# Four fused layers on one core: norms of the prologue on VectorE, weights staged between the passes, an end without GpSimd, spare TensorE products

**Profile.** The page is one execution under the profiler, slowest core; times in us unless marked ns, Lnnn a source line. Parts: engine busy times, 40 slices in busy tenths (PEclk is TensorE's granted clock), DMA queues, the critical chain, the costliest instruction groups (busy, mean ns, idle before and its releaser), DMA issues.

```text
span 2716.7 us, 46503 instructions
## 1 busy us (share of the span) xinstructions
PE 2471.0 (91%) x14115; PEld 1215.3 (45%) x14203; DVE 2004.5 (74%) x3845; ACT 1153.1 (42%) x2197; POOL 1211.4 (45%) x1024
## 2 busy tenths in 40 slices
PE   3699999999999999939999999999999999999982
PEld 1354545454545454514444444444444444444430
DVE  5585858585767676777868778779687886786877
ACT  2475757585757575732323222223232232332221
POOL 3554646454646464625334253243342433333526
PEclk7899999999999999969999999999999999999996
DMA  3444444444545444353222222132222321332222
GB/s 130 149 145 154 141 156 149 158 153 143 163 139 163 138 156 145 103 199 132 86 86 89 97 94 93 58 132 86 92 89 89 103 97 66 111 112 78 89 70 73
DMA packets 155668, 319.38 MB, mean 118 GB/s; under 512 B 17714, under 2 KB 23474, under 8 KB 155458
## 3 DMA queue, kind: packets, MB, share of 16 engines
q1 hardware_dynamic: 145666, 299.13, 33.6%
q10 hardware_dynamic: 9792, 17.83, 1.8%
HBM read 298.85 MB, written 17.86 MB: 117 GB/s over the span
## 4 chain that ended last, share of the span: by engine, by line
PE 40%; issue 7%; DVE 4%; POOL 4%; ACT 1%; DMA 0%; SPq 0%; DVEq 0%; POOLq 0%; ACTq 0%
PE ffn_bank L1337 13%; PE ffn_bank L1339 13%; PE ffn_bank L1338 12%; PE ffn_bank L1330 2%; POOL prod L1258 1%; POOL f L1248 1%; POOL x L1276 1%; PE ffn_bank L1396 1%; PE ffn_bank L1346 1%; ACT g L1458 0%; DVE tmp L1539 0%; DVE g2T_hi L1630 0%; DVE tmp L1579 0%; DMA b<-in_b 0%; DVE g2T_lo L1631 0%
## 5 line engine op out<-in xcount | busy, mean ns | idle before, releaser
L946 DVE CUSTOM_DVE_ANT_0 tiles<-bank,bias 128x512 f32<-128x512 f32 x512 | 324.1, 687 | 139.9 <-PE bank L595 125.4
L760 ACT ACTIVATE tiles<-tiles,nmax 128x512 f32<-128x512 f32 x512 | 363.4, 713 | 56.5 <-DVE nmax L946 56.4
L495 POOL TENSOR_TENSOR bias<-bias,mask_add 128x1024 f32<-128x1024 f32 x128 | 272.0, 2135 | 223.9 <-DMA bias<-in_bias 214.4
L618 PE MATMUL bank<-ident,tiles 128*128 128x128 f32 x2048 | 306.3, 285 | 39.4 <-ACT v L726 17.7
L618 PEld LDWEIGHTS bank<-ident,tiles 128*128 128x128 f32 x2048 | 227.9, 143 | 198.7 <-issue 81.6
L1630 DVE CAST g2T_hi<-g 128x512 f16<-128x512 f32 x256 | 189.7, 741 | 156.5 <-ACT g L1458 151.6
L1631 DVE TENSOR_TENSOR g2T_lo<-g,g2T_hi 128x512 f16<-128x512 f32 x256 | 271.1, 1059 | 8.8
L1458 ACT ACTIVATE g<-ffn_bank,bi 128x512 f32<-128x512 f32 x128 | 88.0, 687 | 362.2 <-PE ffn_bank L1339 331.9
L1258 POOL TENSOR_TENSOR prod<-grid,f 128x512 f32<-128x512 f32 x108 | 166.8, 1570 | 129.4 <-DMA grid<-in_grids 123.3
L1269 POOL TENSOR_TENSOR prod<-grid,f 128x512 f32<-128x512 f32 x64 | 105.1, 1662 | 267.4 <-DVE tmp L1568 145.9
L746 ACT ACTIVATE pT<-bank 128x512 f32<-128x512 f32 x256 | 151.2, 591 | 168.0 <-PE bank L618 168.0
(11 more groups left out here) (256 smaller groups left out, 5105.5 us busy)
## 6 DMA issues: line engine op xcount, KB each, us to landing
bias<-in_bias SPq DMA_DIRECT2D x256, 512.0 KB, 4.0
raw<-in_W_l SPq DMA_DIRECT2D x128, 512.0 KB, 3.3
grid<-in_grids SPq DMA_DIRECT2D x172, 256.0 KB, 3.3
xin<-in_x SPq DMA_DIRECT2D x36, 256.0 KB, 4.0
x2n<-x_rows SPq DMA_DIRECT2D x9, 1024.0 KB, 6.9
out<-outt ACTq DMA_DIRECT2D x36, 256.0 KB, 2.0
x_rows<-tiles ACTq DMA_DIRECT2D x32, 256.0 KB, 3.0
l_rows<-in_rows SPq DMA_DIRECT2D x8, 768.0 KB, 4.4
```

Of the source, the lines that this page charges most:

```text
L495: pool.tensor_tensor(bias[:, n % NB, :, :], bias[:, n % NB, :, :], mask_add[:, u % T, :].unsqueeze(1).to_broadcast([P, 2, S]), ALU.add).th ...
L618: mm = pe.transpose(bank[:, t * P:(t + 1) * P], tiles[:, 4 * (u % NR) + i, t * P:(t + 1) * P], ident[:, :])
L760: act.activation(tile, tile, ACT.Exp, scale=-1.0, bias=nmax[:, u % 2, i:i + 1], accum_out=rsum[:, j, h:h + 1]).then_inc(prob_ready, 1)
L946: dve.tensor_tensor_reduce(tiles[:, 4 * (u % NR) + i, :], bank[:, :], bias[:, half % NB, i % 2, :], -1.0, 3.0e38, ALU.add, ALU.min, nmax[: ...
```

**Old kernel.**

- median of 3 runs: 2718.52 us
- profiled execution, its own time: 2718.5 us
- its span in the trace: 2716.7 us
- TensorE busy: 2471.0 us (91%)
- VectorE busy: 2004.5 us (74%)
- GpSimd busy: 1211.4 us (45%)
- ScalarE busy: 1153.1 us (42%)

**Task.**

```python
# L0: adapter with an expert chosen per sample, then a layer norm
hidden = gelu(x @ down_W.T + down_b)
hidden = where(valid, hidden @ expert_W[idx].T + expert_b[idx], hidden) + domain_emb[idx]
x = layernorm(hidden @ up_W.T + up_b + x) * ln_gamma + ln_beta
# L1: adaptive norm, attention with 16 heads, bias and mask, then a feed-forward of 2048
scale, shift = split(silu(sin_emb(timestep)) @ W_ada + b_ada)
x = layernorm(x) * (1 + scale) + shift
x = x + softmax(where(mask, -inf, q @ k.T / sqrt(32) + bias)) @ v @ Wo + bo
x = x + gelu2((layernorm(x) * g2 + beta2) @ W1 + b1) @ W2 + b2
# L2: feed-forward with the weights of one of 8 experts, and a norm
x = layernorm(gelu(x @ Wi[e] + bi[e]) @ Wo[e] + bo[e] + x) * gamma[e] + beta[e]
# L3: one step of a stencil on the 512 x 512 sheet x
df = -(grad(A0 * x, rows) + grad(A1 * x, columns))
df += 0.5 * (grad2(B0 * x, rows) + grad2(B1 * x, columns) + 2 mixed gradients of B2 * x)
x = maximum(x + df * dt, 0)
```

**Change tried.** The prologue's two norms lose their GpSimd and ScalarE steps: VectorE does them with two fused operations a tile. Transfers of the prologue are issued in another order and into six places of their own, three weight splits of VectorE move behind the norms, and waits for weights move into the loop. The stage for raw weights is now a buffer shared by both passes, so the first four pieces of W1 and the first x2 are loaded before the first pass ends. Transposes ahead of both loops go tile by tile. In the end, five whole grids are loaded into the space of W1 and a stage, all products of the stencil are VectorE's, and the column stencil of the B grids is taken by TensorE with scaled identities. TensorE multiplies identities, unused, in its waits ahead of the loops ("spin").

```diff
@@ transfers of the prologue (SP)
             load_weight(0)
             load_weight(1)
+            for dst, src in VECS[:5]:
+                sp.dma_start(dst, src).then_inc(vec_in, 16)
+            load_weight(2)
             sp.wait_ge(dom_clipped, 1)
             load_expert(slice(0, 1))
-            for dst, src in VECS:
-                sp.dma_start(dst, src).then_inc(vec_in, 16)
+            for dst, src in VECS[5:]:
+                sp.dma_start(dst, src).then_inc(vec_later_in, 16)
+            load_weight(3)
             sp.dma_start(w_ada, ...)
...
@@ after the loop of the first pass (SP)
+            sp.wait_ge(scored, 1 + B * T * H)
+            for i, (src, _) in enumerate(weight_pieces(a)[:NS]):
+                sp.dma_start(staged(stage, i), src).then_inc(stage_in[i], 16)
+            sp.wait_ge(x2_out, 1 + 64)
+            sp.dma_start(stage[:, NS:NS + 2, :]..., x2_dram[0]...).then_inc(stage_in[NS], 16)
@@ TensorE, prologue
+            SPINS = {("xT", 0): 64, ("down",): 38, ("expert",): 50, ("up", 0): 26}
             for key in FIRST[:-C]:
+                spin(7, SPINS.get(key, 0))
...
-            for key in FIRST[-C:]:
-                l0_products(None, key)
-            pe.wait_ge(weights_split, len(WEIGHTS))
+            spin(0, 34)
+            for t in range(T):
+                if t:
+                    spin(0, 14)
+                pe.wait_ge(x1_ready, t + 1)
+                for c in range(C):
+                    mm = pe.transpose(psum[...][:, t * P:(t + 1) * P], xin[:, t, c * P:(c + 1) * P], ident)
+            spin(0, 38)
+            pe.wait_ge(weights_split, 3)
@@ VectorE, prologue (GpSimd's rstd_of_norm and gain, and ScalarE's scale0, scale1 go)
+            def norm_first(which, t):
+                times, plus = ((ln_g, ln_b), (ada[:, 0, :], ada[:, 1, :]))[which]
+                link(dve.scalar_tensor_tensor(out=xin[:, t, :], in0=xin[:, t, :], scalar=mv[:, t, 0:1], in1=times,
+                                              op0=ALU.subtract, op1=ALU.mult))
+                dve.scalar_tensor_tensor(out=xin[:, t, :], in0=xin[:, t, :], scalar=rstd[:, t:t + 1], in1=plus,
+                                         op0=ALU.mult, op1=ALU.add).then_inc(...)
+            rstd_first(0)
+            # norm 0 of two tiles, the ada rows, norm 0 of two tiles, stats1, rstd_first(1), norm 1 of four tiles
             for c in range(C):
                 l0_part(link, None, ("x1T", c))
+            for i in range(3, len(WEIGHTS)):
+                weight_lo(i)
@@ VectorE, first loop
                 take(("k", 0))
+                l0_part(link, it, ("expert_weights",))
@@ second pass, before the loop
-            norm_scale(link, h2, x2n, g2[:, :], range(T), scaled2)
+            for t in range(T):     # two fused operations a tile, as above
+                ...
             for i, (_, hi, lo) in enumerate(PIECES):
-                if i == 2 * C:
+                if i == C:
                     for c in range(C):    # low parts of the transposed h2
...
                 dve.wait_ge(w_hi, i + 1)
                 dve.scalar_tensor_tensor(out=lo, in0=staged(stage, i), scalar=WS, in1=hi, ...).then_inc(w_split, 1)
+            for _ in range(24):                                          # TensorE
+                pe.matmul(psum[7][:, 0:P], ident[:, :], ident[:, :], start=True, stop=True)
@@ the end, VectorE (one call a tile)
+            def last_products(t):
+                # x = f[:, t]: norm and gain, then gain and beta (2 fused operations)
+                for g, dst in ((3, pb[:, 1:D + 1]), (1, pa[:, 1:D + 1]), (2, m2), (4, m1[:, 1:D + 1])):
+                    dve.tensor_tensor(dst, last_grid[g][:, t, :], x, ALU.mult)
+                # 7 operations on 2 columns: ghost columns beside pb, pa, m1
+                dve.tensor_tensor(m0, last_grid[0][:, t, :], x, ALU.mult)
+                dve.tensor_tensor(w, m1[:, 2:D + 2], m1[:, 0:D], ALU.subtract)
+                dve.scalar_tensor_tensor(out=w, in0=w, scalar=0.5, in1=m0, op0=ALU.mult, op1=ALU.subtract)
+                dve.tensor_tensor(msp[1][:, t, :], m2, msp[0][:, t, :], ALU.subtract)
+                dve.tensor_tensor(vsp[1][:, t, :], w, vsp[0][:, t, :], ALU.subtract)
@@ the end, TensorE
+                terms = ((half_id, pb[:, 2:D + 2]), (half_id, pb[:, 0:D]), (half_id, pa[:, 0:D]),
+                         (minus_half_id, pa[:, 2:D + 2]), (minus_id, pb[:, 1:D + 1]))
+                for i, (w, x) in enumerate(terms):
+                    mm = pe.matmul(psum[t][:, :], w, x, start=i == 0, stop=False)
+                if t:
+                    last_stencil(t - 1)
```

More of the change, by code:

```diff
@@ L100 @@
           11: [("k", 3)], 13: [("R", 2)], 17: [("R", 3)]}
-ACT_AFTER = {0: 3, 1: 3, 3: 2, 5: 0, 6: 3, 9: 0, 10: 3, 13: 0, 17: 0}
-ACT_AFTER_OF = {("down",): 3}
+ACT_AFTER = {0: 3, 1: 3, 2: 3, 3: 2, 5: 0, 6: 3, 9: 0, 10: 3, 13: 0, 17: 0}
 DVE_AFTER = {4: 2, 5: 2}
@@ L110 @@
            14: (("rstd", 1),)}
-PROLOGUE_DVE = [("g",), ("e",)] + [(name, t) for name in ("y", "stats0", "stats1") for t in range(T)]
 def attention_slots():
@@ L128, in attention_slots, with weight_pieces, staged, attention_pass @@
     return order
-def attention_pass(nc, a, ada_rows, x2_dram):
+NS = 4
+def weight_pieces(a):
+    w1 = [(a["W1"][c * P:(c + 1) * P, half * 1024:(half + 1) * 1024], (c, half)) for half in range(2) for c in range(C)]
+    w2 = [(a["W2"][k * P:(k + 2) * P, :].rearrange("(k p) n -> p k n", p=P), k) for k in range(0, NF, 2)]
+    return w1[:C] + w2[:2] + w1[C:] + w2[2:]
+def staged(stage, i):
+    v = stage[:, i % NS, :]
+    return v.rearrange("p (k n) -> p k n", k=2) if C <= i < C + 2 or i >= 2 * C + 2 else v
+def attention_pass(nc, a, ada_rows, x2_dram, stage, stage_in):
     order = [(("q", 0), 4), (("k", 0), 5), (("v", 0), 6), (("v", 1), 7)]
@@ L193, in attention_pass @@
         hT = [ctx32[:, h * D // 2:(h + 1) * D // 2].bitcast(F16) for h in range(2)]
-        raw = tiles[:, 0:8, :].rearrange("p (w t) s -> p w t s", w=2)
+        RAWS = [tiles[:, 8, :], tiles[:, 9, :]]
+        RAWS += [tiles[:, 4 * i:4 * i + 4, :].rearrange("p t s -> p (t s)") for i in range(2)]
+        RAWS += [pT[:, 0, 2 * i:2 * i + 2, :, :].rearrange("p i t q -> p (i t q)") for i in range(2)]
         x1T = [sb(f"x1T_{h}", [P, C, S], F16) for h in ("hi", "lo")]
@@ L216, in attention_pass @@
         full = [sem(f"bank{i}_full") for i in range(8)]
-        raw_in = [sem(f"raw{i}_in") for i in range(2)]
+        raw_in = [sem(f"raw{i}_in") for i in range(6)]
         vec_in = sem("vec_in")
+        vec_later_in = sem("vec_later_in")
         dom_in = sem("dom_in")
@@ L345, in raw_view @@
         def raw_view(i, tile):
-            n = tile.shape[-1] * (tile.shape[1] if len(tile.shape) == 3 else 1)
-            v = raw[:, i % 2, :, :].rearrange("p t s -> p (t s)")[:, 0:n]
+            v = RAWS[i]
             return v.rearrange("p (c n) -> p c n", c=tile.shape[1]) if len(tile.shape) == 3 else v
@@ L464, in gain @@
                 times, plus = ((ln_g[:, :], ln_b[:, :]), (ada[:, 0, :], ada[:, 1, :]))[which]
[L465 to L469, removed]
+                pool.wait_ge((scaled0, scaled1)[which], q * T + t + 1)
+                pool_link(base, pool.tensor_tensor(xin[:, t, :], xin[:, t, :], times, ALU.mult))
                 pool.tensor_tensor(xin[:, t, :], xin[:, t, :], plus, ALU.add).then_inc((ln0_ready, x1_ready)[which], 1)
             up_bias(None)
[L473 to L479, removed]
             before_loop = count[0]
-            POOL_LINKS = before_loop + 2 * T
+            POOL_LINKS = 2 * 15 + 2 * T
             pool.wait_ge(rows_out, 16)
@@ L546, in l0_products, with spin @@
                 mm.then_inc(first_full if it is None else full_of(key), 1)
+            def spin(bank, n):
+                for _ in range(n):
+                    pe.matmul(psum[bank][:, 0:P], ident_bf[:, :], ident_bf[:, :], start=True, stop=True)
+            SPINS = {("xT", 0): 64, ("down",): 38, ("expert",): 50, ("up", 0): 26}
             for key in FIRST[:-C]:
+                spin(7, SPINS.get(key, 0))
                 if key == ("down",):
@@ L702, in _ @@
             weight_hi(1)
-            act.wait_ge(vec_in, 16 * len(VECS))
-            for key in FIRST[:C + 2]:
+            for key in FIRST[:C]:
                 l0_part(None, key)
+            act.wait_ge(vec_in, 16 * 5)
+            l0_part(None, ("down",))
             weight_hi(2)
+            l0_part(None, ("expert",))
             weight_hi(3)
[L708 to L711, removed]
             weight_hi(4)
             weight_hi(5)
-            act.wait_ge(weights_split, len(WEIGHTS))
             for c in range(C):
@@ L752, in _ @@
                     for i in range(5):
-                        for key in BESIDE.get(u, []):
-                            if i == ACT_AFTER_OF.get(key, ACT_AFTER.get(u, 4)):
+                        if i == ACT_AFTER.get(u, 4):
+                            for key in BESIDE.get(u, []):
```

(184 more changed lines are left out.)

144 lines of the change are left out of this document (89 added, 55 removed).

**Outcome.** The kernel now needs 3.4% less time.

The changed kernel takes 2625.3 us (median of 4 runs, 2624.03 to 2626.6) against 2718.36 us; the ratio is 0.9658, interval 0.9646 to 0.9671. The profiled execution took 2626.6 us and spans 2624.8 us, 91.9 less than the span of before.

What follows compares the result with a forecast made beforehand. The prediction took TensorE to set the pace in the loops and chains of other engines to bound three stretches outside. Minus 30, minus 8 and minus 24 sum to minus 62 us, giving 2656 us, range 2644 to 2675.

Steps and rivals of the forecast that it cites:

- inside the loops TensorE sets the pace and little changes: Both loops: TensorE sets the pace, little changes; gains come only from three serial stretches outside, where TensorE waits for other engines.
- possible loss: Loop of the first pass: moved expert weights cost 5 us or more in each of eight iterations through VectorE; slower 0.02.
- Prologue: Before the first loop: norms about 26 instead of 40 us, down product near 15, loop starts near 60: minus 30 us.
- Between the passes: Between the loops: norm starts near 1165, first looped work near 1202 instead of 1210.4: minus 8 us.
- End: After the second loop: a tile about 9.5 instead of 14 us on VectorE, TensorE's extra products hidden: minus 24 us.
- The clock: Prologue: a warm clock, with transposes tile by tile, lets the loop start near 60 us; no size of its own.
- the first two terms: Stretch before the first loop, minus 30 us, and stretch between the passes, minus 8 us.
- the third: Stretch after the second loop, to the last product: minus 24 us.

**Why the prediction was right in sign and too small.**

The gain of 93 us has two causes. Three stretches outside the loops, in which TensorE waits for a chain of other engines, became 63.0 us shorter in the traces: 28.9 in the prologue, 5.2 between the passes and 28.9 at the end, as the forecast had it within 1 us in sum; what shortened each is read from the two traces and was not isolated. And the loop of the first pass became 28.9 us shorter, because two small edits ended waits that TensorE had once in each iteration; the forecast had nothing for that. The second loop gave nothing (1426.0 us in both).

- **The step that failed: "inside the loops TensorE sets the pace and little changes".** The loop of the first pass became 28.9 us shorter. The kernel before with only the two edits inside that loop took 2689.0 us, 29.0 less than its 2718.05 us. These are the expert weights' five small VectorE operations, moved ahead of the first scores together with their load, and one evacuation of q by ScalarE one exponential earlier. That TensorE is busy for most of a loop (1019 of 1066 us here) does not mean that it waits for nothing. The list of waits of before, cut to the loop, has 17.7 us of TensorE waiting for ScalarE's v and 12.3 for its q, each exactly once an iteration (8 times, at most 2.2 and 1.5 us). Two rows of that list, 30.0 us, were the missing term, and the diff touched both. The forecast priced the moved operations only as a possible loss.
- **How 1.8 us of VectorE work cost 2.6 us an iteration.** The work on expert weights stood between the scores of two slots, so scores, exponentials, the evacuation of v and TensorE's transposes were late in turn. With that work and its load moved alone the kernel took 2697.1 us, 20.9 less: 14.3 us of waits for v, some 4 us of clock by an estimate, and the rest open. In six iterations of before the granted clock fell from 2.4 to 1.2 GHz behind that wait of 2.2 us, and in its trace an iteration with such a drop takes on average 0.7 us longer than one without; with the move no window of 5 us of the loop from 110 us on shows less than the full clock. With the earlier q alone it took 2712.8 us, 5.3 less: 3.9 of its 12.3 us turned into waits for VectorE, and the clock still fell in six iterations.
- **The moved operations became slower, and it cost almost nothing.** The first three take about 1.2, 2.0 and 2.0 us in their new place, at the median, against 0.28, 0.35 and 0.23 in the old one, while GpSimd is at work there; the fourth, which starts 0.1 us after GpSimd has ended, takes 0.29 in either. VectorE had stood idle for 6.2 us at that point before, waiting for the first scores, and these still come 6.9 to 7.0 us after the evacuation of k (6.9 before; 7.4 in the first iteration). The forecast had feared 5 us or more an iteration here: the five operations do take 6.2 us in a row, and the idle time holds them. The Trainium skill ("SBUF — State Buffer", "SBUF: two separate sides") says that VectorE and GpSimd share a pair of ports as an exclusive lock: where a VectorE instruction runs in a two-port mode, or has two inputs in SBUF while GpSimd reads SBUF, the one that starts second stands until the other's whole instruction is over. The trace agrees as far as it goes: the slowed operations took 2.00 and 2.04 us, and GpSimd's three beside them 6.34 us, or 2.1 each.
- **Prologue: right, with two errors that cancel.** Forecast minus 30 us, measured minus 28.9. The chain was read well: the first split at 9.3 instead of 18.6 us, norms on VectorE alone, transposes by tile. The first looped product was put near 60 and came at 60.9. The down product was put near 15 and came at 13.2 us; from the summed tiles (28.4) to the last pass of the norms (57.3) it took 28.9 us and not 26, of which 2.3 are three passes of 1.53 instead of 0.75 us, each beside a GpSimd operation of 1.6.
- **Between the passes: right in kind.** Forecast minus 8, measured minus 5.2. The norm started 8.9 us sooner after the last product, and 3.7 of this were given back. In the ring of four places ScalarE waited 0.2 to 2.1 us for each of the 12 later pieces, so that VectorE stood 6.5 us for ScalarE's high parts instead of 3.4; and the first four splits took 7.9 us beside GpSimd's work, where four of the later ones take 4.8.
- **End: mechanism right, term too small.** Forecast minus 24 us, measured minus 28.9. A tile was put at 9.5 us and takes 8.2: the seven operations on two columns start 0.07 to 0.19 us apart, some 0.8 us for all, and no pass met GpSimd at work. Four tiles at 1.3 us less come to 5.2, near the 4.9 that the term was short. In the old end, operations of 0.15 to 0.7 us took 1.1 to 1.8 us when GpSimd was at work.
- **The clock: said as part of the prologue's term, and small.** Without any spare products the kernel took 2627.8 us, 2.5 above the 2625.3 with them. They kept the granted clock at full in the last stretch of the prologue, where it is 1.2 GHz without them, but VectorE sets the time there. The few runs of each lie close (2624.0 to 2626.6 with, 2627.3 to 2629.6 without), and the intervals of their ratios overlap, so that it may be less. An estimate of 6 to 9 us, made ahead of that run, counted every product at the lower clock as if it lay on the chain.

So the forecast's terms for what stands outside the loops sum to 62 us, against 63.0 measured (28.9, 5.2 and 28.9). That the sum is so close is partly luck: the first two terms were 3.9 us too large, the third 4.9 too small. What is left of the miss is the loop.

Not tried: taking the prologue's, the middle's and the end's parts one at a time. Their sizes are read from the two traces, and their causes (GpSimd's steps gone, transfers earlier) are argued from the rows and not isolated.

**What to carry to other kernels.**

An engine that is busy for 96% of a loop can still wait for the same thing once an iteration; list its waits in the loop, and hold every moved line of a diff against them, small ones above all, since they are paid once an iteration. Work with slack belongs where its engine waits for the busiest engine, even if it runs slower there, and not between two links of a tight chain. Price the clock by what sets the time: spare products save little where another engine is the chain (2.5 us here), while removing a short wait inside a busy loop can also keep the clock up.

**What the runs showed of the hardware.**

The granted clock fell to 1.2 GHz inside a loop with TensorE 96% busy (1019 of 1066 us), behind a wait of 2.2 us that was ringed by shorter ones: in six of eight iterations before, and again in six with only q moved, and never behind that wait once it was 0.4 to 0.8 us. It did not fall every time for the same wait: at 514.31 us the same 2.21 us of idle time was followed by full clock. Before, an iteration with such a drop was on average 0.7 us longer than one without. Small VectorE operations (128 x 128) of 0.23 and 0.35 us lasted 2.0 us each (the median of 9) while GpSimd worked on the masked bias, in each of the four kernels that have them there.
